# Per-partition one-hots, a one-pass normalisation and another queue for x in a graph layer with a residual layer norm

## What was changed

Three things. The eight one-hots of a half, one `tensor_tensor` of 128x1024 with two broadcast operands, become eight `tensor_scalar` of 128x128, each with its window's number per partition. The normalisation, a subtraction from PSUM into `res` (128x512) and then a multiplication of `res` in place, becomes eight `tensor_scalar` of 128x64 that subtract the mean and multiply in one pass; `ps_new` is then free after the last of them and not after the subtraction. The two transfers of x per half leave SyncE's queue for ScalarE's, and are asked for at step h for half h + 2 and not for half h + 1.

```diff
                 def load_x(h, slot, reused):
                     if reused:
-                        sp.wait_ge(n_turned, h - 1)
-                    load_x_of_half(sp, h, slot)
+                        act.wait_ge(n_turned, h - 1)
+                    load_x_of_half(act, h, slot)
...
-                        if load_next:
-                            load_x(h + 1, s, not (half_is(i, s, -1) or half_is(i, s, 0)))
...
                 if not first:
-                    pe.wait_ge(n_centered, h)
+                    pe.wait_ge(n_normed, h)
...
                             halve_receivers(i)
+                        if has_half(i, s, 2):
+                            load_x(h + 2, 1 - s, nodes_too)
                         if nodes_too:
                             relu_nodes(h, 0, first)
...
-                dve.wait_ge(n_aggr, h + 1)
-                dve.tensor_tensor(result, ps_new[:, :].rearrange("p (u w d) -> p u w d", u=U, w=2),
-                                  meanvar[:, :, 0].rearrange("p (u w) -> p u w", u=U).unsqueeze(3)
-                                  .to_broadcast([P, U, 2, D]), ALU.subtract).then_inc(n_centered, 1)
                 dve.wait_ge(n_std, h + 1)
                 dve.reciprocal(rstd[:, :], std[:, :]).then_inc(n_rstd, 1)
-                dve.wait_ge(n_centered, h + 1)
+                dve.wait_ge(n_aggr, h + 1)
                 dve.wait_ge(n_rstd, h + 1)
 
-                halves = ((0, 1), (1, 2)) if is_last(h) else ((0, 2),)
-                for w, v in halves:
-                    part = result[:, :, w:v, :]
-                    dve.tensor_tensor(part, part, rstd[:, :].rearrange("p (u w) -> p u w", u=U)[:, :, w:v].unsqueeze(3)
-                                      .to_broadcast([P, U, v - w, D]), ALU.mult).then_inc(n_normed, 1)
+                for w in range(2):
+                    for u in range(U):
+                        k = 2 * u + w
+                        row = dve.tensor_scalar(res[:, 2 * slot + w, u * D:(u + 1) * D], ps_new[:, k * D:(k + 1) * D],
+                                                meanvar[:, k, 0:1], rstd[:, k:k + 1], ALU.subtract, ALU.mult)
+                    if w == 1 or is_last(h):
+                        row.then_inc(n_normed, 1)
...
-                    dve.tensor_tensor(onehot[:, slot, :, :], place[:, :].unsqueeze(1).to_broadcast([P, BLOCKS, P]),
-                                      in_block[:, slot, :].unsqueeze(2).to_broadcast([P, BLOCKS, P]), ALU.is_equal)\
-                       .then_inc(onehot_made, 1)
+                    for k in range(BLOCKS):
+                        oh = dve.tensor_scalar(onehot[:, slot, k, :], place[:, :], in_block[:, slot, k:k + 1], None, ALU.is_equal)
+                    oh.then_inc(onehot_made, 1)
```

More of the change, by code:

```diff
@@ L307, in gnn_resnorm @@
         sp_passed = sem("sp_passed")
-        n_centered = sem("n_centered")
         n_normed = sem("n_normed")
@@ L497, in load_windows @@
                               .then_inc(windows_in[slot], 16)
-                def load_x(h, slot, reused):
-                    if reused:
-                        sp.wait_ge(n_turned, h - 1)
-                    load_x_of_half(sp, h, slot)
                 def step(i):
@@ L1104, in fast, with load_x @@
             def fast():
+                def load_x(h, slot, reused):
+                    if reused:
+                        act.wait_ge(n_turned, h - 1)
+                    load_x_of_half(act, h, slot)
                 def step(i):
@@ L1356, in norm_nodes @@
             def norm_nodes(h, slot, use):
-                result = res[:, 2 * slot:2 * slot + 2, :].rearrange("p w (u d) -> p u w d", u=U)
                 if not is_first(use):
                     dve.wait_ge(res_out[slot], 16 * use)
-                dve.wait_ge(n_aggr, h + 1)
-                dve.tensor_tensor(result, ps_new[:, :].rearrange("p (u w d) -> p u w d", u=U, w=2),
-                                  meanvar[:, :, 0].rearrange("p (u w) -> p u w", u=U).unsqueeze(3)
-                                  .to_broadcast([P, U, 2, D]), ALU.subtract).then_inc(n_centered, 1)
                 dve.wait_ge(n_std, h + 1)
                 dve.reciprocal(rstd[:, :], std[:, :]).then_inc(n_rstd, 1)
-                dve.wait_ge(n_centered, h + 1)
+                dve.wait_ge(n_aggr, h + 1)
                 dve.wait_ge(n_rstd, h + 1)
-                halves = ((0, 1), (1, 2)) if is_last(h) else ((0, 2),)
-                for w, v in halves:
-                    part = result[:, :, w:v, :]
-                    dve.tensor_tensor(part, part, rstd[:, :].rearrange("p (u w) -> p u w", u=U)[:, :, w:v].unsqueeze(3)
-                                      .to_broadcast([P, U, v - w, D]), ALU.mult).then_inc(n_normed, 1)
+                for w in range(2):
[5 more added lines that the diff above has]
+                        row.then_inc(n_normed, 1)
             def fast():
```

## What the kernel has to compute

```python
edge_in = concatenate([edges, x[dst], x[src]], -1)          # E x 192
new_edges = relu(edge_in @ We1 + be1) @ We2 + be2           # E x 64
agg = segment_sum(new_edges, dst, num_segments=N)           # N x 64
h2 = relu(concatenate([agg, x], -1) @ Wn1 + bn1)            # N x 128
y = x + h2 @ Wn2 + bn2
out = (y - mean(y, -1)) / sqrt(var(y, -1) + 1e-5)
```

## Where the time went without the edit

| what | value |
|---|---|
| median of three runs | 919.01 us |
| profiled execution: time / span | 915.2 us / 913.4 us |
| busy: TensorE / VectorE / GpSimd / ScalarE | 871.8 / 709.3 / 654.3 / 426.0 us |
| chain that ended last, by engine | SyncE's queue 53%, issue 20%, TensorE 17%, VectorE 5%, DMA 3% |
| 300 to 700 us: TensorE / VectorE / GpSimd busy | 391.8 / 320.9 / 309.0 us |
| 300 to 700 us: GpSimd between gathers, put down to issue | 27.8 + 26.5 + 25.9 us, 263 times |
| 300 to 700 us: TensorE's granted clock, share of the DMA engines | 1.00, 0.86 |

### One profiled run, no edit

One profiled execution on the slowest core, in us unless ns is written; L12 is line 12 of the kernel. 1 busy time (PEld: TensorE's weight loads), 2 busy tenths in 40 slices (PEclk: granted clock), 3 DMA queues, 4 the chain that ended last, 5 costly groups with the idle time before them and its releaser, 6 DMA issues.

```text
span 913.4 us, 31111 instructions
## 1 busy us (share of the span) xinstructions
PE 871.8 (95%) x8293; PEld 766.6 (84%) x8293; DVE 709.3 (78%) x2721; ACT 426.0 (47%) x888; POOL 654.3 (72%) x604
## 2 busy tenths in 40 slices
PE   7889999999999999999999999999999999999985
PEld 6678888888888888888898888888888888888874
DVE  7346878788788877878877887887787887878776
ACT  1335545545445454544544545455455455454431
POOL 6777777777777776778777777777777777777300
PEclk9699999999999999999999999999999999999998
DMA  4477888898888888788888898888888889888762
GB/s 103 113 193 185 218 225 208 222 229 213 223 218 224 216 215 221 204 220 227 216 218 222 216 224 214 224 215 225 223 207 227 222 214 221 219 218 220 205 169 71
DMA packets 384844, 188.78 MB, mean 207 GB/s; under 512 B 186393, under 2 KB 368898, under 8 KB 384817
## 3 DMA queue, kind: packets, MB, share of 16 engines
q1 hardware_dynamic: 253463, 104.33, 46.3%
q10 hardware_dynamic: 112538, 64.83, 23.5%
q0 software_dynamic: 18816, 19.31, 11.9%
HBM read 136.58 MB, written 51.75 MB: 206 GB/s over the span
## 4 chain that ended last, share of the span: by engine, by line
SPq 53%; issue 20%; PE 17%; DVE 5%; DMA 3%; ACT 1%; POOL 0%; DVEq 0%; ACTq 0%; POOLq 0%
SPq L496 27%; SPq L383 10%; SPq L458 6%; SPq L484 5%; PE ps_nh L841 3%; PE ps_msg L787 2%; DMA windows<-messages 2%; PE ps_s L738 2%; SPq L450 2%; SPq L465 2%; PE ps_nh L806 1%; PE ps_msg L814 1%; PE ps_new L823 1%; PE ps_eh L755 1%; DMA messages<-rec 1%
## 5 line engine op out<-in xcount | busy, mean ns | idle before, releaser
L614 POOL DMA_INDIRECT sender<-in_x,gather_ids x196 | 231.7, 1182 | 59.8 <-issue 59.5
L610 POOL DMA_INDIRECT edge_recv<-in_x,gather_ids x196 | 205.4, 1048 | 78.7 <-issue 56.9
L619 POOL DMA_INDIRECT edge_recv<-in_x,gather_ids x196 | 215.1, 1098 | 60.1 <-issue 56.7
L1038 ACT ACTIVATE nhid<-ps_nh,bn_c 128x512 f32<-128x512 f32 x196 | 135.4, 691 | 183.3 <-PE ps_nh L841 178.9
L841 PE MATMUL ps_nh<-onehot,windows 128*128 128x128 f32 x1568 | 217.0, 281 | 0.9 <-DVE onehot L1387 0.9
L841 PEld LDWEIGHTS ps_nh<-onehot,windows 128*128 128x128 f32 x1568 | 190.1, 191 | 17.7 <-issue 17.6
L787 PE MATMUL ps_msg<-we2n,ehid 128*128 128x128 f32 x784 | 110.8, 285 | 11.6 <-DVE sum_t L1340 10.6
L1387 DVE TENSOR_TENSOR onehot<-place,in_block 128x1024 f32<-128x1024 f32 x98 | 119.6, 1220 | 0.0
L1346 DVE BATCH_NORM_STATS2 stats<-ps_new 128x6 f32<-128x64 f32 x784 | 111.8, 214 | 5.0 <-PE ps_new L823 5.0
L806 PEld LDWEIGHTS ps_nh<-node_t,wn_xx 64*128 64x128 f32 x1568 | 95.5, 188 | 22.2 <-issue 22.2
L806 PE MATMUL ps_nh<-node_t,wn_xx 64*128 64x128 f32 x1568 | 109.2, 279 | 4.3 <-ACT nhid L1038 4.3
(11 more groups left out here) (133 smaller groups left out, 1315.5 us busy)
## 6 DMA issues: line engine op xcount, KB each, us to landing
windows<-messages SPq DMA_DIRECT2D x784, 65.0 KB
messages<-rec ACTq DMA_DIRECT2D x97, 260.0 KB
xt<-in_x SPq DMA_DIRECT2D x195, 128.0 KB
out<-res ACTq DMA_DIRECT2D x97, 256.0 KB
xwin<-in_x SPq DMA_DIRECT2D x196, 96.0 KB
edge_recv<-in_edge_attr ACTq DMA_DIRECT2D x97, 128.0 KB
edge_recv<-in_x,gather_ids POOLq DMA_INDIRECT x392
rel_b<-rels SPq DMA_DIRECT2D x49, 128.0 KB
```

The source lines that it names most:

```text
L610: pool.indirect_dma_start(out=edge_recv[:, s, u, D:2 * D], out_offset=None, in_=x, in_offset=bass.IndirectOffsetOnAxis(ap=gather_ids[:, s, ...
L614: pool.indirect_dma_start(out=sender[:, s, u * D:(u + 1) * D], out_offset=None, in_=x, in_offset=bass.IndirectOffsetOnAxis(ap=gather_ids[: ...
L619: pool.indirect_dma_start(out=edge_recv[:, s, u, D:2 * D], out_offset=None, in_=x, in_offset=bass.IndirectOffsetOnAxis(ap=gather_ids[:, s, ...
L1038: act.activation(nhid[:, w, :], ps_nh2[w][:, :], ACT.Relu, bias=bn1_c[:, 0:1]).then_inc(n_relu, 1)
```

## Forecast, written ahead of the run

SyncE's queue was taken as the limit, with TensorE and GpSimd close behind. GpSimd's 11.1 us of waits in 400 allowed at most 24 us over 850; counting on 14 gave 905 us, range 888 to 922.

## Measured

The edit cost 3.2% of the run time.

The kernel became slower: 947.71 us (median of four runs, 946.43 to 950.91) against 918.37 us before (median of four, with a run of 917.73 us beside the three above), a ratio of 1.0324 with a 95% interval of 1.0291 to 1.0356. The profiled execution took 946.4 us, its span is 944.3 us.

What follows compares the result with a forecast made beforehand.

Steps and rivals of the forecast that it cites:

- The size of the normalisation: VectorE's normalisation: eight instructions should cost about what eight statistics of 128x64 take, 1.14 us, where two passes took 1.4 us.
- The one-hots were sized right: VectorE's one-hots: eight compares should take some 1.1 to 1.8 us against 1.22 us before.
- VectorE isn't the limit: VectorE in the steady stretch: its changed normalisation and compares would cost about the same as before and not set the time.
- the PSUM of the new rows is freed later: `ps_new` in the normalisation: freeing it later has slack; no time was put on it.
- The move of x: SyncE's queue: taking off x's two transfers, 1.33 us per half, ends its limit; a gain of 14 us was counted on.
- a little over half: Share counted on, 14 us, of the at most 24 us gained if GpSimd's 11.1 us of waits in 400 vanish.
- an earlier arrival of the windows: VectorE's wait for the windows, 43.6 us in 400, mostly goes, but that isn't the gain.
- other engines stand close behind SyncE: Steady stretch: TensorE, busy 391.8 of 400 us, and GpSimd, with about 11 us of real waits, stand behind SyncE.
- The strongest way to slower: Small VectorE instructions and x on ScalarE slow GpSimd by 0.3 us a step pair or more: about 930 us; slower 0.22.

## Looking back

### Why the prediction was wrong

**The main cause.** The change is slower because the normalisation in one pass is longer than the two passes that it replaced, 2.11 us a half against 1.37, and VectorE, which takes its instructions in the program's order, then comes late to the residual sum (`sum_t`) that TensorE waits for. With the two passes put back and everything else kept, the kernel took 904.62 us, 1.3% less than before the change, where the whole change took 3.2% more. The one-hots matter beside it: with the old one-hot put back and the new normalisation kept it took 927.49 us.

**The size of the normalisation failed.** The prediction sized eight normalising instructions of 128x64 by the eight statistics of 128x64 from the same PSUM, 1.14 us, and so expected a small saving against the old 1.37. They took 2.11 us. Shape and source were right, the operands weren't looked at: the statistics have no number per partition, a normalising instruction has two. Measured side by side, an instruction of this shape took 0.13 us with constants, 0.19 with one number per partition and 0.26 with two; eight times the 0.12 us of the two numbers is the 1 us that was missing.

**The one-hots were sized right, but the sum left them out.** The range given was 1.1 to 1.8 us for eight compares against 1.22 for one instruction; they took 1.66. Together VectorE's work per half grew by 0.74 + 0.44 = 1.18 us.

**"VectorE isn't the limit" failed.** The prediction rested this on VectorE's work hardly growing, and didn't look at what waits for VectorE. What counts is one place in VectorE's order of work, the residual sum. Already before the change TensorE waited there for 7.1 of its 8.2 idle us in 400. With only the move of x that wait was gone, and VectorE stood idle before the sum for about 1.5 us in one half of a step and 0.34 (median) in the other. The added work uses up the smaller slack:

| kernel, x moved in each | work added on VectorE per half | TensorE's longest wait for the sum |
|---|---|---|
| new one-hots alone | 0.44 us | none |
| new normalisation alone | 0.74 us | 0.3 us |
| both, the whole change | 1.18 us | 0.8 us |

After the change TensorE waited 16.7 us in 400 for the sum, once in each of 22 steps, 0.76 us a step, and VectorE was busy 370 of 400 us. That the PSUM of the new rows is freed later cost nothing of its own, as predicted: TensorE's next write there needs the residual sum, which VectorE makes only after that normalisation. The starts of VectorE's subtraction for the receivers, once in each step, show the step's length (count, duration, first and last start); the kernel after:

```profile
L1317 DVE TENSOR_TENSOR xparts<-xwin,xparts x36: 943/948/953, 163.1 to 790.9; 128x768 fp32r<-128x768 f32 x36
```

The kernel with only the move of x:

```profile
L1318 DVE TENSOR_TENSOR xparts<-xwin,xparts x38: 947/948/1018, 161.7 to 792.6; 128x768 fp32r<-128x768 f32 x38
```

(790.9 - 163.1)/35 = 17.94 us after, (792.6 - 161.7)/37 = 17.05 with only the move of x; the same view of the kernel before gives 17.46. Of the 0.89 us between the first two TensorE's wait is 0.76; the profile puts the other 0.13 down to no wait, and its cause stays open.

**The move of x was right in sign and near in size, with some luck.** The prediction counted on 14 us, "a little over half" of the 24 us that GpSimd's waits allowed, and held that an earlier arrival of the windows of message records, for which VectorE waited, wasn't the gain. With the move alone the kernel took 900.17 us, 17.7 us less. GpSimd's waits did shrink, from 11.1 to 4.5 us in 400, but TensorE set the end there, busy 399.4 of 400 us, while SyncE waited 59.2 us for it. What was won is TensorE's idle time, 8.2 us in 400 before and 0.6 with the move; over the prediction's 850 us of steady work that makes some 16 us (an estimate). Nearly all of that idle time was the wait for VectorE's residual sum, and VectorE's wait for the windows, 43.6 us before, went with it. That other engines stand close behind SyncE was right. Beside the two changes on VectorE the move is worth nothing: with them 945.54 us without the move (ratio 1.0306) and 947.71 with it (1.0324), intervals that overlap.

**The strongest way to slower named the wrong engine.** It said that small VectorE instructions and the transfers on ScalarE would lengthen the gathers, at about 930 us. The gathers became shorter, 0.96 us on average between 300 and 700 us against 1.13 before, and GpSimd waited 69.4 us for TensorE. The transfers on ScalarE cost nothing that these runs show.

The Trainium skill's page "VectorE: DVE Perf Modes" says in its section "Rules for kernel authors" of chained operations: "Minimize op *count*, not sems". The traces agree in direction: 16 instructions a half in place of three raised VectorE's busy time by 123 us, though they read and write fewer elements. The count alone isn't the cause: by the side-by-side timing eight instructions with constants would take about 8 x 0.13 = 1.04 us (an estimate), less than the two passes' 1.37.

### What to carry to other kernels

Size a VectorE instruction by a row with the same kinds of operands, not only the same shape: a number per partition cost 0.06 us in each instruction here, so many short instructions with two of them can lose to fewer long ones with broadcast operands. An engine's busy share doesn't say how much it can take on; look at the one instruction in its queue that a saturated engine waits for, and count the slack in front of it, in each half of the loop by itself. When a change has parts on different engines, the gain of one (17.7 us) is hidden whole if another part makes a new limit.

### What the runs showed of the hardware that was not expected

A gather on GpSimd took longer when it started while VectorE was in an instruction with two SBUF tensors. The kernel with the one-hot put back, timeline of GpSimd and VectorE:

```profile
604.80 0.94 POOL L602 DMA_INDIRECT edge_recv<-in_x,gather_ids  x1 [0.30 <-issue]
605.63 1.22 DVE L1383 TENSOR_TENSOR onehot<-place,in_block 128x1024 f32<-128x1024 f32 x1
606.05 1.62 POOL L606 DMA_INDIRECT sender<-in_x,gather_ids  x1 [0.31 <-issue]
607.75 2.11 DVE L1366 TENSOR_SCALAR res<-ps_new,meanvar,rstd 128x64 f32<-128x64 f32 x8
607.97 0.94 POOL L611 DMA_INDIRECT edge_recv<-in_x,gather_ids  x1 [0.30 <-issue]
```

The gather that starts inside the one-hot takes 1.62 us, those beside it and beside the normalisation from PSUM 0.94. Between 100 and 800 us of that kernel 80 gathers start inside a one-hot and took 1.60 to 1.94 us; 120 start inside the normalisation and took 0.94 to 0.95, and 40 that were under way when a one-hot started took 0.94 to 0.95 too. With eight compares in its place, after the change:

```profile
606.98 1.66 DVE L1384 TENSOR_SCALAR onehot<-place,in_block 128x128 f32<-128x128 f32 x8
607.14 0.94 POOL L606 DMA_INDIRECT sender<-in_x,gather_ids  x1 [0.30 <-issue]
```

The mean gather between 300 and 700 us was, with x moved in each, 1.11 us with both old forms, 1.03 with only the one-hots changed, 1.10 with only the normalisation changed and 0.96 with both. The Trainium skill's page "SBUF — State Buffer", section "SBUF: two separate sides", says that VectorE and GpSimd share a pair of ports, that of a VectorE instruction with two SBUF inputs and a GpSimd operation that reads SBUF the one that starts first has it whole, and that the other blocks. 1.62 against 0.94 us agrees, and so do the 0.94 us of the gathers that started before the one-hot; no run here shows the ports themselves. The shorter gathers bought no time here: by their chains TensorE and VectorE set the step in all four kernels.
